# Reordering the tokenizer's front end: VectorE's chunks first, parameter arithmetic between them, GpSimd's long products and late weight loads moved back

## The diff under test

VectorE: the squares of lambda, the rates, the positions and the attention columns become functions that are called between the steps of the chunks, and the steps are written out in a new order. ScalarE: the parameters' exponential `pE` stands behind the deviations of the first layer norm. GpSimd: the two long products come first, in the other order, and wait for the last chunk's numerator. VectorE's rounding of `pTI` stands between the normalisations. Loads: four late weight loads wait for TensorE's first chunk, and `small` is loaded ahead of `attw`.

```diff
             sp.dma_start(cst, a["constants"]).then_inc(s["cst_in"], 16)
+            sp.wait_ge(s["gi_ps"], 1)
             sp.dma_start(w1a, a["L0_ffn_W1"]).then_inc(s["ffn0_in"], 16)
...
             act.dma_start(tokw, a["tok_weights"]).then_inc(s["tokw_in"], 16)
+            act.dma_start(small, a["small"]).then_inc(s["small_in"], 16)
             act.dma_start(attw, a["attn_weights"]).then_inc(s["attw_in"], 16)
-            act.dma_start(small, a["small"]).then_inc(s["small_in"], 16)
...
-            act.wait_ge(s["args"], 2)
-            nc.scalar.activation(pE, pAR, ACT.Exp).then_inc(s["trg"], 1)
...
             deviation(0, NC - 1)
+            act.wait_ge(s["args"], 2)
+            nc.scalar.activation(pE, pAR, ACT.Exp).then_inc(s["trg"], 1)
...
-            dve.wait_ge(s["ssm_in"], 16)
-            link(v.tensor_scalar(q64[:, 2, :], lam[:, 0, :], 1e-8, None, ALU.add))
...
+            def rates():
+                dve.wait_ge(s["small_in"], 16)
+                dve.wait_ge(s["ssm_in"], 16)
+                dve.wait_ge(s["mexp"], 1)
+                v.tensor_scalar(q64[:, 1, :], lam[:, 1, :], dt[:, :], 1.0 / (2.0 * math.pi), ALU.mult, ALU.mult)
+                v.tensor_scalar(q64[:, 0, :], lam[:, 0, :], dt[:, :], None, ALU.mult).then_inc(s["dtl"], 1)
+            def lambda_squared():
+                dve.wait_ge(s["ssm_in"], 16)
+                link(v.tensor_scalar(q64[:, 2, :], lam[:, 0, :], 1e-8, None, ALU.add))
+                v.tensor_tensor(q64[:, 3, :], q64[:, 2, :], q64[:, 2, :], ALU.mult)
+                link(v.tensor_tensor(q64[:, 4, :], lam[:, 1, :], lam[:, 1, :], ALU.mult))
+                link(v.tensor_tensor(q64[:, 3, :], q64[:, 3, :], q64[:, 4, :], ALU.add))
+                v.reciprocal(q64[:, 3, :], q64[:, 3, :]).then_inc(s["lam2"], 1)
+            def positions():
+                dve.wait_ge(s["small_in"], 16)
+                dve.wait_ge(s["cst_in"], 16)
+                v.tensor_scalar(peb[:, :], cst[:, C_PE:C_PE + L], col(B3), None, ALU.add)
+                link(v.tensor_copy(h0v[:, :, 0], col(CLS).to_broadcast([128, NI])))
+            def attention_columns():
+                dve.wait_ge(s["attw_in"], 16)
+                v.tensor_scalar(winsw[:, 64:128], winsw[:, 64:128], -1.0, None, ALU.mult)
+                v.tensor_scalar(col(BANG), col(BANG), 1.0 / (2.0 * math.pi), None, ALU.mult)
+                v.tensor_scalar(col(BDEC), col(BDEC), 0.5, None, ALU.mult)
+                v.tensor_tensor(col(BISW), col(BISW), vec(V_SGN), ALU.mult).then_inc(s["attw"], 1)
...
-            bounded(0)
-            for c in range(NC):
-                if c + 1 < NC:
-                    bounded(c + 1)
+            def numerator(c):
                 dve.wait_ge(s["mexp"], c + 2)
                 h = hf[c]
                 v.scalar_tensor_tensor(gate[:, h], emis[:, h], 2.0, emis[:, h], ALU.add, ALU.mult).then_inc(s["numer"], 1)
-                if c:
-                    gated(c - 1)
-                if c >= 2:
-                    embedded(c - 2)
-            gated(NC - 1)
-            embedded(NC - 2)
-            embedded(NC - 1)
-            dve.wait_ge(s["args"], 2)
-            link(v.tensor_scalar(pS, pTI, MAGIC, -MAGIC, ALU.add, ALU.add))
-            v.tensor_tensor(pTI, pTI, pS, ALU.subtract).then_inc(s["fracs"], 1)
+            bounded(0)
+            positions()
+            numerator(0)
+            bounded(1)
+            gated(0)
+            numerator(1)
+            bounded(2)
+            gated(1)
+            embedded(0)
+            numerator(2)
+            rates()
+            bounded(3)
+            gated(2)
+            embedded(1)
+            numerator(3)
+            attention_columns()
+            gated(3)
+            embedded(2)
+            lambda_squared()
+            embedded(3)
...
-            for c in range(NC):
-                normalise(0, c)
+            normalise(0, 0)
+            dve.wait_ge(s["args"], 1)
+            link(v.tensor_scalar(pS, pTI, MAGIC, -MAGIC, ALU.add, ALU.add))
+            normalise(0, 1)
+            v.tensor_tensor(pTI, pTI, pS, ALU.subtract).then_inc(s["fracs"], 1)
+            normalise(0, 2)
+            normalise(0, 3)
...
+            pool.wait_ge(s["cst_in"], 16)
+            pool.wait_ge(s["dtl"], 1)
+            pool.wait_ge(s["numer"], NC)
+            powers = spread(cst[:, C_PWR:C_PWR + NPW], 2, NS)
+            for k, dst in ((1, pTI), (0, pAR)):
+                p.tensor_tensor(dst, powers, spread(q64[:, k, :], 1, NPW), ALU.mult).then_inc(s["args"], 1)
             pool.wait_ge(s["ssm_in"], 16)
             cmul(q(6), q(7), bc4[:, 2, :], bc4[:, 3, :], bc4[:, 0, :], bc4[:, 1, :], q(10))
...
-            pool.wait_ge(s["cst_in"], 16)
-            pool.wait_ge(s["dtl"], 1)
-            powers = spread(cst[:, C_PWR:C_PWR + NPW], 2, NS)
-            for k, dst in enumerate((pAR, pTI)):
-                p.tensor_tensor(dst, powers, spread(q64[:, k, :], 1, NPW), ALU.mult).then_inc(s["args"], 1)
```

## The program it belongs to

```python
# tokenizer: 16 images, 64 patches of 16x16 pixels each, 128 channels
g       = patches @ W1n.T + b1n          # W1n, W2n: weights with noise from eps_in, eps_out
x_gate  = g * tanh(softplus(g))
h       = (x_gate * (patches @ W2n.T + b2n)) @ W3.T + b3 + position
h       = concat([cls, h], axis=1)       # 65 tokens per image
# layer 0: x + givens_recurrence(layernorm(x)); x + expert_choice_moe(layernorm(x))
# layer 1: x + state_space_convolution(layernorm(x)); x + moe(layernorm(x))
# the convolution's kernel, from parameters alone:
Ab = exp(dt * Lam);  Bb = Bc * (Ab - 1) / (Lam + 1e-8);  V = exp(dt * Lam * l)
K  = real(einsum(C * Bb, V))
```

## Where the time went without the edit

| what | value |
|---|---|
| median of 3 runs | 299.94 us (299.69 to 300.56) |
| the profiled execution: its own time | 302.12 us |
| the profiled execution: its span | 300.3 us |
| TensorE (PE) busy | 261.0 us, 87% |
| VectorE (DVE) busy | 177.6 us, 59% |
| GpSimd (POOL) busy | 133.3 us, 44% |
| ScalarE (ACT) busy | 127.5 us, 42% |
| shares of the chain that ended last | PE 58%, DVE 24%, ACT 7%, DMA 6%, issue 4% |

### One profiled run, no edit

The page is one execution under the profiler, slowest core; times in us unless marked ns, Lnnn a source line. Parts: engine busy times, 40 slices in busy tenths (PEclk is TensorE's granted clock), DMA queues, the critical chain, the costliest instruction groups (busy, mean ns, idle before and its releaser), DMA issues.

```text
span 300.3 us, 5553 instructions
## 1 busy us (share of the span) xinstructions
PE 261.0 (87%) x1686; PEld 221.8 (74%) x1687; DVE 177.6 (59%) x464; ACT 127.5 (42%) x321; POOL 133.3 (44%) x146
## 2 busy tenths in 40 slices
PE   8948958682999999998599699999999999895985
PEld 8827636461987895466359499999999999883874
DVE  2497699338849635479799466843433344148830
ACT  4052846662265235125121734444455544403552
POOL 0291021599994000009506757777666555601200
PEclk9976977998799999999857999999999999997799
DMA  7920000000000000002246878888989884050001
GB/s 268 416 79 1 0 1 0 0 2 0 0 0 0 2 0 2 1 0 72 64 138 239 304 251 280 301 283 287 312 310 314 307 309 147 17 143 3 17 26 30
DMA packets 17503, 37.01 MB, mean 123 GB/s; under 512 B 2879, under 2 KB 9414, under 8 KB 17226
## 3 DMA queue, kind: packets, MB, share of 16 engines
q1 hardware_dynamic: 13706, 32.99, 32.4%
q0 software_dynamic: 2080, 2.15, 2.4%
q10 hardware_dynamic: 1696, 1.61, 1.6%
HBM read 34.06 MB, written 4.74 MB: 129 GB/s over the span
## 4 chain that ended last, share of the span: by engine, by line
PE 58%; DVE 24%; ACT 7%; DMA 6%; issue 4%; ACTq 1%; DVEq 0%; POOLq 0%; POOL 0%
PE PS L770 14%; PE PS L763 14%; DMA ssm<-in_ssm 3%; PE PS L451 3%; PE PS L851 3%; PE PS L859 3%; DVE kern L1292 2%; PE PS L641 1%; PE PS L479 1%; ACT R L1042 1%; PE PS L562 1%; PE PS L653 1%; PE PS L648 1%; PE PS L655 1%; DMA moe_out_rows<-R,ixs 1%
## 5 line engine op out<-in xcount | busy, mean ns | idle before, releaser
L1454 DVE TENSOR_TENSOR R<-PS,b1blk 128x512 f32<-128x512 f32 x48 | 33.2, 691 | 42.0 <-PE PS L763 42.0
L763 PE MATMUL PS<-R 128*128 x384 | 51.3, 276 | 2.5 <-DVE R L1448 1.7
L770 PE MATMUL PS<-R 128*128 128x128 f32 x384 | 50.7, 275 | 0.6 <-ACT R L1055 0.6
L1055 ACT ACTIVATE R<-R 128x512 f32<-128x512 f32 x48 | 30.1, 630 | 46.5 <-DVE R L1454 46.5
L763 PEld LDWEIGHTS PS<-R 128*128 128x128 f32 x384 | 46.7, 192 | 3.4 <-issue 3.2
L770 PEld LDWEIGHTS PS<-R 128*128 128x128 f32 x384 | 46.6, 192 | 0.8 <-ACT R L1055 0.8
L1681 POOL DMA_INDIRECT moe_out_rows<-R,ixs x32 | 31.4, 981 | 21.3 <-ACT R L1051 13.8
L1676 POOL DMA_INDIRECT R<-moe_rows,tabd x17 | 19.7, 1157 | 20.2 <-DVE tabd L1436 12.5
L451 PE MATMUL PS<-cst 128*128 128x256 f32 x102 | 28.4, 429 | 0.0
L451 PEld LDWEIGHTS PS<-cst 128*128 128x128 f32 x102 | 21.9, 219 | 4.4 <-issue 1.0
L1650 POOL TENSOR_TENSOR R<-R 128x1024 f32<-128x1024 f32 x8 | 20.6, 2609 | 0.1
(11 more groups left out here) (352 smaller groups left out, 524.6 us busy)
## 6 DMA issues: line engine op xcount, KB each, us to landing
R<-in_experts_w SPq DMA_DIRECT2D x48, 512.0 KB, 4.7
R<-in_L_ffn_W SPq DMA_DIRECT2D x2, 1024.0 KB, 11.4
R<-in_patches SPq DMA_DIRECT2D x2, 512.0 KB, 6.2
cst<-in_constants SPq DMA_DIRECT2D x1, 725.0 KB, 8.4
moe_rows<-R SPq DMA_DIRECT2D x1, 520.0 KB
residual_rows<-R SPq DMA_DIRECT2D x1, 520.0 KB
R<-in_tok_weights ACTq DMA_DIRECT2D x1, 512.0 KB, 4.2
RF<-in_L_ffn_Wf SPq DMA_DIRECT2D x2, 256.0 KB, 2.9
```

What stands on the lines that cost most here:

```text
L763: last = mm(PS[:, j % RING, c * CAP:(c + 1) * CAP], ring[j][:, c * 128:(c + 1) * 128], xTs[:, bass.ds(begin, CAP)], start=True, stop=True)
L770: last = mm(PS[:, 4 + j % RING, 128:256], hs[:, j % RING, c * CAP:(c + 1) * CAP], ring[j][:, F1 + c * D:F1 + (c + 1) * D], start=c == 0, s ...
L1055: nc.scalar.activation(hs[:, j % RING, :], hpre[:, j % RING, :], ACT.Silu).then_inc(s["hss"], 1)
L1454: v.tensor_tensor(hpre[:, j % RING, :].rearrange("p (c q) -> p c q", c=4), PS[:, j % RING, :].rearrange("p (c q) -> p c q", c=4), bias, AL ...
```

## On the chip

The edit hardly moved the run time (+0.43%).

The changed kernel takes 300.96 us (median of 20 runs, 299.46 to 302.11) against 299.71 us for the kernel before (20 runs, 299.05 to 301.27): a ratio of 1.0043, 95% interval 1.0023 to 1.0063, so some 1.25 us slower. Measured once more beside the experiments it took 300.49 us against 300.19 us, ratio 1.0035 (0.9982 to 1.0089), an interval that also holds no change at all.

The account below looks back on a forecast made before the run. The prediction took the tokenizer's chunk hand-offs in the first 36 us as the bound: 5.3 us gained, nearly all lost to a serial chain, then product holds and 0.3 to 0.5 us, about +2 us: 302.0 us, 299.0 to 304.2.

Parts of the forecast that it names:

- The main cause: Tokenizer chunks: the bound of c+1 behind the numerator of c loses overlap, eating nearly all of the 5.3 us early start.
- The first term: VectorE's start on the chunks: the first bound comes some 5.3 us earlier than 15.25 us; later loads only help.
- The second term: VectorE and ScalarE per chunk: one serial chain, with embedding about 4.2 us; last gate begins near 25.3 us, before 25.7.
- The third term: GpSimd's two products, 4.35 us, start near 24.3; small attention product and gate's first step meet one each; gate ends 28 to 30.
- The small terms: Rounding steps between the normalisations and parameter exponential behind the deviations: add an estimated 0.3 to 0.5 us.
- the sum: Whole kernel: all later stages hang on the front end, so the forecast is about +2 us; slower had chance 0.6.
- This step of the sum: Front end after the last token product and warming matmuls: centring begins at 30 to 32.5 us, 29.85 before.
- the sign of the other outcome: Start of centring: 1.5 us early if products spare the last gate and the clock stays high, then 298.5 us; faster 0.2.
- the other side: Faster outcome: the clock stays high between chunks and products do not hold the last gate, giving 298.5 us; chance 0.2.

## Afterwards

### Why the prediction was right, and where its terms were off

I forecast a kernel 2 us slower (302.0 us, 299.0 to 304.2); it is 1.25 us slower (300.96 us against 299.71, ratio 1.0043, interval 1.0023 to 1.0063).

*The main cause.* The early start of the chunks is spent again by VectorE's new order, in which the bound of chunk c+1 stands behind the numerator of chunk c. ScalarE takes the exponential of that bound ahead of the logarithm of chunk c, so numerator, bound, exponential, logarithm, exponential and gate run one after the other. The first bound came 5.3 us earlier (9.95 us instead of 15.25) and the last gate ended 0.4 us earlier (26.75 instead of 27.17), because the last two chunks took 4.18 and 4.17 us instead of 2.04 and 1.70; of the last one, 1.02 us is GpSimd's product and not the order. Two runs show that it is the order: with that order alone put into the kernel before, the time rose from 300.19 to 305.32 us; with the bounds put ahead again in the changed kernel, the last gate ended at 24.22 us and VectorE's last recurrence step 2.4 us earlier (52.82 instead of 55.25). That second kernel took 299.09 us, a gain too small for six runs to show.

*The first term, a first bound 5.3 us earlier, held* to 0.05 us. The loads sent later show no cost: with them alone the kernel before used the state-space parameters at 10.92 us (12.60 and 11.43 in two profiles without them) and took 299.02 us, against 300.19 and 298.98 in two sets of runs without them.

*The second term, 4.2 us from gate to gate as one serial chain, was a little too large.* Gates began 3.5, 4.2 and 3.2 us apart: no embedding lies between the first two gates, and the last chunk has no further bound ahead of its logarithm. The last gate began at 24.27 us, not near the 25.3 that I forecast.

*The third term, GpSimd's products, was mis-sized.* I had the attention columns' small product and the last gate meet one product each, so that the gate ended at 28 to 30 us. The small product went by at 23.38 us, 0.04 us before GpSimd began, and only the gate's first step was held, 1.44 us instead of 0.42; the gate ended at 26.75. With the bounds put ahead again in the changed kernel, where the order of arrival differs, a step of 128x1 was held for 1.89 us just as forecast. When the products were moved behind the last embedding, the gate's step fell to 0.42 us and the last recurrence step came 1.1 us earlier, although the products then held the rounding step (2.11 us instead of 0.93); the median was 301.53 us, and how this microsecond was lost in the runs without a trace stays open.

*The small terms cost nothing.* The parameter exponential behind the deviations delays ScalarE's table load, but from the end of the last normalisation to the first recurrence step it is 3.78 us against 3.76 before; the rounding steps moved the last normalisation by at most 0.1 us. I had 0.3 to 0.5 us for both together.

*Why the sum was still nearly right: partly by luck.* I let the first centring begin at 30 to 32.5 us, where before it began at 29.85; it began at 28.68. This step of the sum failed, and the start that I had named as the sign of the other outcome, centring 1.5 us early, nearly came, without the 298.5 us that I tied to it. Taken from the first profile of before alone, my terms should have ended the front end 2 us later; in the changed kernel's profile its last normalisation ends at 35.98 us, 0.18 us earlier than there (36.16). That profile of before was a late one: in a second one the state-space load landed 1.2 us earlier and the last normalisation ended at 34.32 us, 1.7 us ahead of the changed kernel. The changed kernel does not wait for this load (its recurrence ended at 55.25 and 54.89 us in two profiles, that of the kernel before at 55.40 and 53.57), so it neither loses nor wins with it. Between those two lies the measured 1.25 us. How often the load lands late, over all runs, cannot be read from so few profiles (a third with the same loads, of the kernel with the serial order alone, used the parameters at 12.83 us, late again), so the share of the front end in the 1.25 us is argued and not shown. Another part of the kernel could make the same difference: the routing stage behind the recurrence took 17.1 us in two of the three profiles with the old order on VectorE, and 19.4 to 20.6 us in the other one and in all five with a new order. From the last recurrence step to the end the eight profiles took 239.0 to 250.1 us, far more scatter than the 1.25 us in question.

*The clock took a part that I had only on the other side.* With TensorE busy for 1.4 of 4 us from 20 to 28 us, its clock stayed high there and fell to 0.61 from 28 to 32. From the last gate's end to the first centring it was 1.93 us instead of 2.68; then the first four centrings took 1.94 us instead of 1.04, which is most of the 1.17 us that they began earlier.

### What to carry to other kernels

Before moving a step of a loop to start it earlier, follow one item through all engines: where another engine's program order puts item c+1 ahead of item c, the step that feeds c+1 has to stay ahead as well, or the pipeline becomes a chain. Read a gain at the last item's end, not at the first one's start: here 5.3 us at the first bound were 0.4 us at the last gate. And take a second profile of the kernel before when the difference in question is of the size of its scatter.

### What the runs showed of the hardware

While GpSimd's products ran, VectorE's steps on two SBUF operands were held at both sizes that met one: a step of 128x256 took 1.44 us instead of 0.42 in the changed kernel, and one of 128x1 took 1.89 us instead of 0.15 with the bounds put ahead again. The Trainium skill, "SBUF — State Buffer", section "SBUF: two separate sides", describes an exclusive lock on a shared port pair, held for a whole instruction; the rows agree. A rounding step on one operand of 128x1088 was slow beside them too, 2.11 us instead of 0.93, with the products moved behind the last embedding. Which goes first when both arrive together differed between two profiles of one program. In the routing stage of the first profile of before, VectorE's scan and a product of GpSimd began within 0.01 us, and the scan waited:

```profile
70.95 1.54 DVE L1268 TENSOR_TENSOR_SCAN rt<-rt 128x65 f32<-128x65 f32 x1
```

```profile
70.94 1.40 POOL L1645 TENSOR_TENSOR R<-R 128x576 f32<-128x576 f32 x1
```

In its second profile the scan went first:

```profile
69.11 0.30 DVE L1268 TENSOR_TENSOR_SCAN rt<-rt 128x65 f32<-128x65 f32 x1
```

```profile
69.11 1.49 POOL L1645 TENSOR_TENSOR R<-R 128x576 f32<-128x576 f32 x1
```

From the last recurrence step to the end of the routing it is 19.44 us in the one and 17.11 in the other. So one program differs from itself by 2.3 us here, by 1.8 us in the front end and by 2.7 us in the last stage (22.48 and 19.75 us from its first product), where the granted clock over the first products was 0.54 in the one and 1.00 in the other: together most of the 7.7 us between the two spans, 300.3 and 292.6. Of eight profiles two had the short routing, the second one of before and that of the kernel before with its loads moved. Whether the change makes it rarer, these profiles cannot tell.
